# Gate rows by way of device memory, two-multiplication mask products and a root of two weights in a ViT layer with routed experts

### Which function is being tuned?

```python
h = tokens(x) + b                                     # 64 images, 196 tokens, 192 channels
h = h + attention(layernorm(h))                       # 12 heads, bias taken by distance buckets
xf = layernorm(h)
logits = xf @ router_w.T                              # 8 experts
scores = sigmoid(logits)
_, idx = top_k(scores + balance_bias, 2)
tw = take_along_axis(scores, idx)
tw = tw / (tw.sum(-1, keepdims=True) + 1e-20)
combine = (one_hot(idx, 8) * tw[..., None]).sum(1)    # zero but for two experts of a token
hh = square(relu(einsum("nc,ech->neh", xf, w1)))
y = einsum("neh,ehc->nec", hh, w2)
h = h + square(relu(xf @ w_fc_sh)) @ w_proj_sh + einsum("nec,ne->nc", y, combine)
```

### What does the change do?

The gate rows are first stored to a tensor in device memory, and the 16 copies of a pair read from there, the one to 64 rows ahead of the one to 128. The mask products on POOL multiply by the column and then by 1.0. The normalised weights of the two chosen experts (2 x 4 columns) are rooted in place of all 8 experts' (32 columns), and the root is put in place by the two one-hot masks afterwards.

```diff
+        gate_rows = nc.dram_tensor("gate_rows", (PAIRS, EXPERTS, PT), f32).ap()
...
             def gates(f):
                 emptied(sp, "gt", f)
+                sp.dma_start(gate_rows[f], comb_t).then_inc(gates_out_done, 16)
                 if f:
                     emptied(sp, "fc", f - 1, RT - 1)
                 else:
                     sp.wait_ge(fc_low_ready, len(FC_LOW_AT))
+                sp.wait_ge(gates_out_done, 16 * (f + 1))
                 for e in range(EXPERTS):
                     tile, second = divmod(3 * e, 2)
-                    source = comb_t[e:e + 1, :]
+                    source = gate_rows[f, e:e + 1, :]
                     whole, part = (tile + 1, tile) if second else (tile, tile + 1)
                     rows = slice(64, 128) if second else slice(0, 64)
-                    sp.dma_start(gate[:, whole, :], source.unsqueeze(1).to_broadcast([1, 128, PT])).then_inc(gate_in[whole], 16)
-                    sp.dma_start(gate[rows, part, :], source.unsqueeze(1).to_broadcast([1, 64, PT])).then_inc(gate_in[part], 16)
+                    sp.dma_start(gate[rows, part, :], source.to_broadcast([64, PT])).then_inc(gate_in[part], 16)
+                    sp.dma_start(gate[:, whole, :], source.to_broadcast([128, PT])).then_inc(gate_in[whole], 16)
...
                         pool.tensor_scalar(own_tile[:, buf, e, half, :], ident[0:HALF, 0:HALF],
-                                           diff[:, pair % 2, 2 * img + half, at:at + 1], None, ALU.mult)
+                                           diff[:, pair % 2, 2 * img + half, at:at + 1], 1.0, ALU.mult, ALU.mult)
...
                         last = pool.tensor_scalar(bias_tile[:, buf, e, half, lo:hi], near_masks[:, half, lo:hi],
-                                                  diff[:, pair % 2, 2 * img + half, at:at + 1], None, ALU.mult)
+                                                  diff[:, pair % 2, 2 * img + half, at:at + 1], 1.0, ALU.mult, ALU.mult)
...
             def root(f):
                 pool.wait_ge(comb_wide, f + 1)
-                pool.tensor_tensor(comb[:, 1].rearrange("q t e -> q (t e)"), comb[:, 0].rearrange("q t e -> q (t e)"),
+                pool.tensor_tensor(weight[:, 2].rearrange("q a t -> q (a t)"), weight[:, 1].rearrange("q a t -> q (a t)"),
                                    plus_half[:], ALU.pow).then_inc(comb_root, 1)
...
             def route(f):
...
-                then(nc.vector.tensor_tensor(kept[:, 0], hot[:, 0], hot[:, 1], ALU.add))
-                then(nc.vector.tensor_tensor(kept[:, 1], kept[:, 0], sig[:, 2], ALU.mult))
-                then(nc.vector.tensor_reduce(weight_sum[:, 0], kept[:, 1], AX.X, ALU.add))
-                then(nc.vector.tensor_scalar(weight_sum[:, 1], weight_sum[:, 0], 1e-20, None, ALU.add))
-                nc.vector.reciprocal(weight_sum[:, 2], weight_sum[:, 1]).then_inc(comb_ready, 1)
+                then(nc.vector.tensor_tensor(kept[:], hot[:], sig[:, 2:3].to_broadcast([HALF, 2, TILES, EXPERTS]), ALU.mult))
+                then(nc.vector.tensor_reduce(weight[:, 0], kept[:], AX.X, ALU.add))
+                then(nc.vector.scalar_tensor_tensor(out=weight_sum[:, 0], in0=weight[:, 0, 0], scalar=1e-20, in1=weight[:, 0, 1],
+                                                    op0=ALU.add, op1=ALU.add))
+                then(nc.vector.reciprocal(weight_sum[:, 1], weight_sum[:, 0]))
+                nc.vector.tensor_tensor(weight[:, 1], weight[:, 0], weight_sum[:, 1:2].to_broadcast([HALF, 2, TILES]),
+                                        ALU.mult).then_inc(comb_wide, 1)
+
+            def kept_gates(f):
+
+                dve.wait_ge(comb_root, f + 1)
+                nc.vector.tensor_tensor(kept[:], hot[:], weight[:, 2].unsqueeze(3).to_broadcast([HALF, 2, TILES, EXPERTS]),
+                                        ALU.mult).then_inc(comb_ready, 1)
                 dve.wait_ge(comb_ready, 2 * f + 1)
-                nc.vector.tensor_tensor(comb[:, 0], sig[:, 2], weight_sum[:, 2].unsqueeze(2).to_broadcast([HALF, TILES, EXPERTS]),
-                                        ALU.mult).then_inc(comb_wide, 1)
-
-            def kept_gates(f):
-
-                dve.wait_ge(comb_root, f + 1)
-                nc.vector.tensor_tensor(comb[:, 2], comb[:, 1], kept[:, 0], ALU.mult).then_inc(comb_ready, 1)
+                nc.vector.tensor_tensor(comb[:], kept[:, 0], kept[:, 1], ALU.add).then_inc(comb_ready, 1)
```

More of the change, by code:

```diff
@@ L220, in vit_kernel @@
         minus_half = sb("minus_half", [HALF, TILES])
-        plus_half = sb("plus_half", [HALF, TILES * EXPERTS])
+        plus_half = sb("plus_half", [HALF, 2 * TILES])
         x = sb("x", [128, TILES, KX, HALF])
@@ L255, in vit_kernel @@
         kept = sb("kept", [HALF, 2, TILES, EXPERTS])
-        weight_sum = sb("weight_sum", [HALF, 3, TILES])
-        comb = sb("comb", [HALF, 3, TILES, EXPERTS])
+        weight = sb("weight", [HALF, 3, 2, TILES])
+        weight_sum = sb("weight_sum", [HALF, 2, TILES])
+        comb = sb("comb", [HALF, TILES, EXPERTS])
         small_t = sb("small_t", [LAST_ROWS + EXPERTS, PT])
@@ L288, in vit_kernel @@
             sem("logits_in"), sem("routing"), sem("comb_wide"), sem("comb_root"), sem("comb_ready"))
-        gate_in = [sem(f"gate_in_{i}") for i in range(RT)]
+        gates_out_done, gate_in = sem("gates_out_done"), [sem(f"gate_in_{i}") for i in range(RT)]
         hid_ready = sem("hid_ready")
@@ L785, in route @@
                 then(last)
-                then(nc.vector.tensor_tensor(kept[:, 0], hot[:, 0], hot[:, 1], ALU.add))
-                then(nc.vector.tensor_tensor(kept[:, 1], kept[:, 0], sig[:, 2], ALU.mult))
-                then(nc.vector.tensor_reduce(weight_sum[:, 0], kept[:, 1], AX.X, ALU.add))
-                then(nc.vector.tensor_scalar(weight_sum[:, 1], weight_sum[:, 0], 1e-20, None, ALU.add))
-                nc.vector.reciprocal(weight_sum[:, 2], weight_sum[:, 1]).then_inc(comb_ready, 1)
-                dve.wait_ge(comb_ready, 2 * f + 1)
-                nc.vector.tensor_tensor(comb[:, 0], sig[:, 2], weight_sum[:, 2].unsqueeze(2).to_broadcast([HALF, TILES, EXPERTS]),
+                then(nc.vector.tensor_tensor(kept[:], hot[:], sig[:, 2:3].to_broadcast([HALF, 2, TILES, EXPERTS]), ALU.mult))
[4 more added lines that the diff above has]
+                nc.vector.tensor_tensor(weight[:, 1], weight[:, 0], weight_sum[:, 1:2].to_broadcast([HALF, 2, TILES]),
                                         ALU.mult).then_inc(comb_wide, 1)
@@ L797, in kept_gates @@
                 dve.wait_ge(comb_root, f + 1)
-                nc.vector.tensor_tensor(comb[:, 2], comb[:, 1], kept[:, 0], ALU.mult).then_inc(comb_ready, 1)
+                nc.vector.tensor_tensor(kept[:], hot[:], weight[:, 2].unsqueeze(3).to_broadcast([HALF, 2, TILES, EXPERTS]),
+                                        ALU.mult).then_inc(comb_ready, 1)
+                dve.wait_ge(comb_ready, 2 * f + 1)
+                nc.vector.tensor_tensor(comb[:], kept[:, 0], kept[:, 1], ALU.add).then_inc(comb_ready, 1)
             def gated_tile(f, i):
@@ L1028, in gates_transposed @@
                     last = nc.tensor.transpose(ring("gt", f)[0:EXPERTS, t * HALF:(t + 1) * HALF],
-                                               comb[:, 2, t, :], ident[0:HALF, 0:HALF])
+                                               comb[:, t, :], ident[0:HALF, 0:HALF])
                 full(last, "gt", f)
```

### What does the profiler show before the change?

How to read it: one execution, slowest core, us unless ns; L and a number is a source line. 1 busy time by engine, 2 the same in 40 slices (tenths; PEclk the granted TensorE clock), 3 DMA queues, 4 the chain that set the end, 5 groups by cost and what they waited for, 6 DMA issues and landing times.

```text
span 664.6 us, 7653 instructions; the slowest of 8 cores (658.7 to 664.6 us)
## 1 busy us (share of the span) xinstructions
PE 425.1 (64%) x2474; PEld 340.2 (51%) x2474; DVE 211.0 (32%) x923; ACT 203.5 (31%) x657; POOL 306.0 (46%) x473
## 2 busy tenths in 40 slices
PE   8876679888747744995586449974643366532453
PEld 5764457576535634774465247753423265432342
DVE  1524354566521321665133114651220042000001
ACT  0145355556323322454233223641321011000000
POOL 3089999988935333489463143994300003000000
PEclk9777778789578757897876677996756778766875
DMA  7901000000588885003888870028888800888883
GB/s 223 283 22 38 18 19 20 20 0 2 16 27 28 30 26 20 1 2 11 28 27 30 28 43 2 2 8 28 28 30 28 33 12 1 26 26 30 27 27 45
DMA packets 13720, 21.89 MB, mean 33 GB/s; under 512 B 2376, under 2 KB 10992, under 8 KB 13424
## 3 DMA queue, kind: packets, MB, share of 16 engines
q1 hardware_dynamic: 13680, 21.40, 50.9%
HBM read 10.55 MB, written 1.20 MB: 18 GB/s over the span
## 4 chain that ended last, share of the span: by engine, by line
SPq 33%; PE 22%; POOL 15%; issue 10%; DMA 9%; DVE 7%; ACT 2%; POOLq 1%; DVEq 0%
SPq L387 22%; SPq L388 10%; DMA gate<-small_t 8%; PE bank L877 5%; POOL bias_tile L459 4%; PE bank L1041 4%; POOL own_tile L453 4%; PE bank L942 3%; POOL comb L469 2%; PE bank L887 2%; PE bank L972 2%; POOL bias_tile L464 2%; PE bank L955 2%; PE bank L996 2%; DMA x<-in_x 1%
## 5 line engine op out<-in xcount | busy, mean ns | idle before, releaser
L453 POOL TENSOR_SCALAR own_tile<-ident,diff 98x98 f32<-98x98 f32 x192 | 101.8, 548 | 147.6 <-DVE low L734 134.6
L1041 PE MATMUL bank<-w_out,hid 128*98 128x192 f32 x448 | 110.3, 394 | 74.5 <-ACT hid L597 73.0
L548 ACT ACTIVATE probs<-probs,low 98x196 f32<-98x196 f32 x192 | 86.5, 453 | 169.8 <-DVE low L734 169.6
L1041 PEld LDWEIGHTS bank<-w_out,hid 128*98 128x98 f32 x448 | 84.6, 204 | 84.0 <-ACT hid L597 78.2
L807 DVE SCALAR_TENSOR_TENSOR hid<-bank,gate 128x392 f32<-128x392 f32 x48 | 26.7, 565 | 285.3 <-DMA gate<-small_t 132.9
L459 POOL TENSOR_SCALAR bias_tile<-near_masks,diff 98x112 f32<-98x112 f32 x192 | 105.0, 564 | 0.0
L877 PE MATMUL bank<-x2t,w_fc 128*128 128x392 f32 (+1 forms) x280 | 80.0, 425 | 28.3 <-DVE hid L807 28.3
L877 PEld LDWEIGHTS bank<-x2t,w_fc 128*128 128x128 f32 (+1 forms) x280 | 61.3, 230 | 30.4 <-DVE hid L807 29.3
L724 DVE SCALAR_TENSOR_TENSOR bank<-wide_masks,diff,bank 98x140 f32<-98x140 f32 x192 | 60.7, 362 | 43.4 <-PE bank L942 43.4
L955 PE MATMUL bank<-ident,probs 98*98 98x98 f32 x384 | 58.0, 287 | 23.2 <-DVE hid L807 19.9
L734 DVE CUSTOM_DVE_ANT_0 probs<-bank,bias_tile 98x196 f32<-98x196 f32 x192 | 61.2, 356 | 36.2 <-POOL bias_tile L464 35.7
(11 more groups left out here) (93 smaller groups left out, 379.5 us busy)
## 6 DMA issues: line engine op xcount, KB each, us to landing
gate<-small_t SPq DMA_DIRECT2D x32, 196.0 KB, 22.3
x<-in_x SPq DMA_DIRECT2D x16, 294.0 KB, 4.5
gate<-small_t SPq DMA_DIRECT2D x32, 98.0 KB, 18.4
gate<-in_w_fc SPq DMA_DIRECT2D x1, 1792.0 KB, 10.0
w_out<-in_w_out SPq DMA_DIRECT2D x1, 1344.0 KB
out<-h SPq DMA_DIRECT2D x8, 147.0 KB
hid<-in_w_qk SPq DMA_DIRECT2D x1, 640.0 KB, 8.2
w_tok<-in_w_tok SPq DMA_DIRECT2D x1, 576.0 KB, 4.8
```

The source lines that it names most:

```text
L453: pool.tensor_scalar(own_tile[:, buf, e, half, :], ident[0:HALF, 0:HALF], diff[:, pair % 2, 2 * img + half, at:at + 1], None, ALU.mult)
L548: last = nc.scalar.activation(probs[:, N % PROB_BUFS, half, :], probs[:, N % PROB_BUFS, half, :], ACT.Exp, bias=low[:, N % PROB_BUFS, half ...
L1041: last = nc.tensor.matmul(y_bank(f, b)[0:HALF, (t % 2) * C:(t % 2 + 1) * C], hid[:, j, t * HALF:(t + 1) * HALF], w_out[:, j, :], start=n = ...
```

### How long did it take before?

| | |
|---|---|
| time, median of 3 runs | 666.87 us |
| profiled execution, its own time | 666.4 us |
| its span, slowest core (core 6) | 664.6 us |
| busy: PE, DVE, ACT, POOL | 425.1, 211.0, 203.5, 306.0 us |
| DMA queue q1 | 21.40 MB, 50.9% of 16 engines' span |
| chain that ended last | SPq 33%, PE 22%, POOL 15%, issue 10%, DMA 9%, DVE 7% |
| DVE's wait for `gate` | 132.9 us in 11 times |
| issue on the queue of a copy to 128 partitions of `gate` (L387), of one to 64 (L388) | 7.465, 3.725 us (medians) |
| first landing of such a copy, the shortest | 9.6 us |
| load of x, 294.0 KB, issue to landing | 4.5 us (median) |
| POOL's mask products, L453 and L459, 192 of each | 548 and 564 ns each |
| POOL's root for layer norm, 4 columns, L424 | 1.04 us in the chain |

### What was expected?

The prediction took the gate copies to bound the four gate stages, with PE's work left afterwards. From 666.9 us it took 186 (stages) and 15 (root) and added 12 (late first gates): 478 us, range 452 to 520.

### What happened to the run time?

Change in run time: -37.4%.

The kernel takes 419.05 us (median of 4 runs, 415.41 to 419.80) against 666.97 us before in the same sets of runs: the ratio is 0.6259, 95% interval 0.6200 to 0.6317. The ratio is taken from fast runs alone: two of the four, 418.52 and 419.59 us, count as slow because the cores of one die were slower than those of the other, and they lie between the two fast ones. The profiled execution took 419.8 us and its slowest core spans 418.0 us.

What follows compares the result with a forecast made beforehand.

Steps and rivals of the forecast that it cites:

- four stages: Stages where a pair's gates are spread: copies stop setting the pace, PE's work is left, saving 42 + 42 + 53 + 49 = 186 us.
- root: POOL's root for 8 columns in place of 32: 1.7 us estimated against 5.47 us, saving 15 us in four pairs.
- late first gates: Start of each pair's gates: the store and its wait add a landing, mostly covered before; 12 us charged in all.
- mask products: POOL's mask products with a second multiplication: no row with two operations, taken as free, 0 us.
- PE's busy time of each stage, scaled from its clock to 0.85 and divided by 87.5%: Estimate of what remains of each gate stage once copies stop setting the pace: 49, 53, 37 and 35 us.
- The windows: Lengths of the four gate stages in the kernel before, taken as 90 to 95 us each.
- 42 us for the last stage: Last gate stage: 42 us taken, not 35, as product, gating and second product follow each other without attention beside them.
- the slower side: Broadcast reads stay at 7.47 us per 196 KB, POOL's 384 products gain 0.1 us each: about 690 us; slower 0.04.

### Why was the prediction too slow by 59 us?

**The main cause of the gain was named rightly.** It is the source of the gate copies. Before, each of the 16 copies of a pair read one partition of SBUF over and over: 196 KB (200,704 bytes) in 7.465 us on the queue, 26.9 GB/s, so that a pair's gates took some 90 us, four times, and everything behind them waited. With these copies alone read from device memory the kernel fell from 668.2 to 454.3 us; with everything but them it stayed at 637.5 us. That it was the single partition was shown by copies of the same size from 128 partitions of SBUF (of other numbers, not the gates), which landed in 2.3 us and not 22.3 us (one run, 407.6 us). The Trainium skill, "SBUF — State Buffer", section "Door 1: The DMA port swizzle", has 27.6 GB/s for a transfer whose partitions are 0 to 3 and so share one DMA port. The trace agrees with 26.9 GB/s, though no run here looked at ports as such.

**What failed is the size of four terms.** The sum was 666.9 - 186 (four stages) - 15 (root) + 12 (late first gates) + 0 (mask products) = 478 us.

- *PE's busy time of each stage, scaled from its clock to 0.85 and divided by 87.5%.* This yardstick for the first three stages was taken from the stretch ahead of the first gates, where POOL was busy 67.10 of 73.00 us. PE's share and clock there were in part what POOL's pace left it, not what PE can do: with the shorter mask products of the full change about the same work took 69.2 us, with PE busy 90% of them at a clock of 0.90. With the gate copies alone changed, the first pair's stage had PE busy 46.81 of 51.30 us (91%) at 0.91, so the share and the clock both came out higher than assumed. The windows were too short as well: 276 us in sum, where the three stages from ACT's copy to the last gated tile took 294.1 us. Over the whole stages the yardstick would leave 154 us, and 146.3 us came. The saving expected was 42, 42 and 53 us, and 48.3, 48.5 and 51.0 us came: 11 us more, some 8 from the yardstick and 3 from the windows.
- *42 us for the last stage, where product, gating and second product follow each other.* It took 32.1 us with the gate copies alone changed. The forecast had raised 35 us to 42 us for a chain of latencies; there is none in its steady part, for the next tile's product and the second products of earlier tiles fill PE while DVE and ACT work, and PE was busy 29.63 of 32.10 us. With it the saving was 60.0 us and not 49 us, and the tail after it shrank by 3.1 us more.
- *"I charge 12 us for late first gates."* Nothing was lost against before: in each pair of the kernel before the first gated tile starts 10.2 to 10.4 us after ACT's copy, as the old copies were also slow to land at first; with the gate copies alone changed it is 8.1 to 10.6 us, in the full change 6.8 to 9.6 us. The cost is real but was paid already. With neither the store nor the slow landing (the copies from 128 partitions) the last two stages are 11.2 us shorter in sum than in the full change.
- *The second multiplication, taken as free.* It made POOL's products shorter, 548 and 564 ns to 354 and 358 ns. Alone that is worth 18.6 us, in the full change some 22 us, nearly all of it ahead of the first gates, where POOL had been busy 62.54 of 63.30 us (from 34.7 to 98 us). The forecast saw that POOL paces the attention and used it only for the slower side. The rows of before could not tell the sign; the range could have allowed for either.

Together: 11 + 11 + 3 + 12 + 22 = 59 us, less 2 us as the root gave 13 us and not 15 us, makes 57 of the 59 us. The root itself was sized well: 1.65 us for 8 columns, where 1.7 us was estimated and 5.46 us stood before; its 3.8 us a time, 15 us in four pairs, came through as 12.1 us beside the old copies and 13.4 us beside the new ones.

**The clock took part.** While PE waited for gates the granted clock was 0.69 to 0.72; with the gate copies alone changed the same stages show 0.82 to 0.93, and in the full change 0.90 to 0.96. The rows show it follow PE's work. In the first gate stage before, from 192 to 200 us, PE was busy 2.32 of 8.00 us and the clock was 0.50, the level of 1.2 GHz. From 200 to 208 us PE was busy throughout, and the clock was 0.50 in the first half and 0.91 in the second. Between the first two gate stages of the full change it is 1.00, the level of 2.4 GHz, with PE busy 31.38 of 33.30 us. The Trainium skill, "TensorE: Matmul & The Clock Gate", Part 1, says that the throttled state is the default and that activity releases it; this trace agrees with the second half, and no run here shows what the default is. With the gate copies alone changed, PE's busy time in the four stages fell from 201.1 to 161.8 us for about the same products. So of the 207.8 us saved in them some 39 us are PE's faster work, and the rest is time in which PE no longer stood idle. No run changed the clock without the waits, so that the clock is only an effect of them is argued and not shown.

### What carries over to other kernels?

When a row is broadcast to many partitions by DMA, read the rate: here some 27 GB/s with the DMA engines 80% busy was the mark of copies that all read one partition. A detour through device memory removed that limit and brought 213.8 us. The detour has its price: a kernel without it, whose copies read other numbers from 128 partitions, was some 11 us faster than the full change, measured once. When you size what is left after a wait goes, take the share of time that an engine can be busy from a stretch that this engine itself paces, and count stages from the first to the last piece of their work. Where an engine is busy 99% of a stretch, an edit to its instructions moves that stretch either way: if no row shows the edit's cost, it belongs in the range on both sides. And look for a wait under "issue" too: the profile put only half of DVE's wait for the gates (132.9 of some 258 us) down to the copies.

### What did the runs show of the hardware that was not expected?

- POOL's multiplication of a mask by a column takes 548 ns (98x98) and 564 ns (98x112) with one operation, and 354 and 358 ns when a second multiplication by 1.0 is written into the same instruction. The three kernels with the first form and the four with the second agree to the nanosecond in these means. Why is open; no run here looked inside.
- POOL's root costs 1.04 us for 4 columns, 1.65 us for 8 and 5.46 us for 32, about 0.16 us for each further column.
- Copies of 196 KB, 16 in a row on one queue, land after 22.3 us when they read one partition, after 6.4 us when they read one row of device memory, and after 2.3 us when they read 128 partitions (one run).
